# In the scan's two-wait instructions, the wait written first is exchanged

**Trace summary.** How to read it: one execution, slowest core, us unless ns; L and a number is a source line. 1 busy time by engine, 2 the same in 40 slices (tenths; PEclk the granted TensorE clock), 3 DMA queues, 4 the chain that set the end, 5 groups by cost and what they waited for, 6 DMA issues and landing times.

```text
span 752.2 us, 41925 instructions; the slowest of 8 cores (747.4 to 752.2 us)
## 1 busy us (share of the span) xinstructions
PE 608.8 (81%) x15947; PEld 526.6 (70%) x15947; DVE 588.6 (78%) x3793; ACT 294.4 (39%) x1638; POOL 365.9 (49%) x1557
## 2 busy tenths in 40 slices
PE   5766895578989889888888889999998888988733
PEld 1333474467888788787787888888888877887621
DVE  3887675888888888887787788877777888887645
ACT  2333512334645335534343344443334433433221
POOL 2344257555555555555555555545545555552030
PEclk9655755555555555555555555555555555555555
DMA  7920000000000000000000000000000000000000
GB/s 184 303 76 2 1 1 1 3 3 5 5 4 5 4 4 5 4 5 4 4 5 5 4 4 4 5 3 5 4 5 5 4 5 4 4 3 12 2 1 7
DMA packets 5038, 13.48 MB, mean 18 GB/s; under 512 B 1116, under 2 KB 2468, under 8 KB 4708
## 3 DMA queue, kind: packets, MB, share of 16 engines
q1 hardware_dynamic: 4836, 10.80, 5.0%
HBM read 10.53 MB, written 0.26 MB: 14 GB/s over the span
## 4 chain that ended last, share of the span: by engine, by line
DVE 37%; PE 30%; issue 9%; ACT 5%; POOL 1%; DVEq 1%; POOLq 0%
PE s_ps L1291 12%; PE s_ps L1310 7%; DVE r_rec L1509 7%; DVE r_rec L1501 5%; DVE r_rec L1493 5%; DVE r_th_mid L1487 4%; ACT r_th L1186 4%; PE s_ps L1380 2%; DVE r_rec L1520 2%; DVE c_e L1554 2%; DVE r_rec L1513 2%; PE s_ps L1930 2%; PE s_ps L1281 1%; PE s_ps L1419 1%; DVE c_n_in L1544 1%
## 5 line engine op out<-in xcount | busy, mean ns | idle before, releaser
L1291 PE MATMUL s_ps<-r_th,w_c_mid 128*128 128x2 bf16 x2048 | 178.1, 171 | 64.0 <-ACT r_th L1186 62.2
L1186 ACT ACTIVATE r_th<-r_rec 128x4 f32<-128x4 f32 x512 | 105.9, 207 | 267.9 <-DVE r_rec L1509 259.4
L1291 PEld LDWEIGHTS s_ps<-r_th,w_c_mid 128*128 128x128 bf16 x2048 | 136.7, 105 | 92.8 <-ACT r_th L1186 88.7
L1291 PE MATMUL s_ps<-r_th,w_c_hi 128*128 128x2 bf16 x2048 | 166.9, 165 | 0.0
L1129 POOL TENSOR_TENSOR r_scaled<-r_coef,r_rec 128x8 f32<-128x8 f32 x512 | 104.0, 203 | 108.9 <-DVE r_rec L1501 96.9
L1310 PE MATMUL s_ps<-hidden,w_hh_hi 128*128 128x2 bf16 x1536 | 145.6, 165 | 3.0 <-DVE hidden L1526 2.9
L1142 POOL TENSOR_TENSOR r_rec<-r_scaled,r_rec 128x8 f32<-128x8 f32 x512 | 108.4, 212 | 75.9 <-DVE r_rec L1509 27.0
L1310 PE MATMUL s_ps<-hidden,w_hh_mid 128*128 128x2 bf16 x1536 | 145.3, 165 | 0.0
L1291 PEld LDWEIGHTS s_ps<-r_th,w_c_hi 128*128 128x128 bf16 x2048 | 142.4, 108 | 0.2
L1310 PE MATMUL s_ps<-c_h_mid,w_hh_hi 128*128 128x2 bf16 x1536 | 134.6, 165 | 0.0
L1291 PE MATMUL s_ps<-r_th_mid,w_c_hi 128*128 128x2 bf16 x2048 | 126.8, 166 | 1.4 <-DVE r_th_mid L1487 0.8
(11 more groups left out here) (336 smaller groups left out, 1575.3 us busy)
## 6 DMA issues: line engine op xcount, KB each, us to landing
l_w<-in_w_gate_up SPq DMA_DIRECT2D x1, 1408.0 KB, 20.2
g_w_f<-in_gate_w SPq DMA_DIRECT2D x1, 768.0 KB, 8.6
g_w_f<-in_up_w SPq DMA_DIRECT2D x1, 768.0 KB, 10.2
g_w_f<-in_down_w SPq DMA_DIRECT2D x1, 768.0 KB, 12.2
g_ih<-in_w_ih SPq DMA_DIRECT2D x1, 768.0 KB, 13.2
c_w<-in_w_hh SPq DMA_DIRECT2D x1, 768.0 KB, 15.3
l_qkv<-in_w_qkv SPq DMA_DIRECT2D x1, 768.0 KB, 22.1
l_w<-in_w_down SPq DMA_DIRECT2D x1, 704.0 KB, 21.6
```

Of the source, the lines that this page charges most:

```text
L1186: nc.scalar.activation(th[:], q, ACT.Tanh).then_inc(tanh_ready, 1)
L1291: return nc.tensor.matmul(out[:, n * B:(n + 1) * B], w[:, m, n * P:(n + 1) * P], x[:, m], start=False, stop=True, skip_group_check=True)
```

**Starting point.**

- time, median of 3 runs: 750.79 us (750.31 to 751.37)
- the profiled execution's own span: 752.2 us, slowest of 8 cores (747.4 to 752.2)
- PE busy: 608.8 us (81%)
- VectorE (DVE) busy: 588.6 us (78%)
- GpSimd (POOL) busy: 365.9 us (49%)
- ScalarE (ACT) busy: 294.4 us (39%)
- chain that ended last, by engine: DVE 37%, PE 30%, issue 9%, ACT 5%, POOL 1%, DVEq 1%
- granted TensorE clock from 130 to 685 us: 0.50 in each of four stretches

**Computes.**

```python
def _derivative(q, p, drive, coupling, bias):
    i_couple = jnp.tanh(q) @ coupling.T
    dq = q - q ** 3 / 3.0 - p + drive + i_couple + bias
    dp = EPSILON * (q + ALPHA - BETA * p)
    return (dq, dp)

def _rk4_step(q, p, drive, coupling, bias):
    dq1, dp1 = _derivative(q, p, drive, coupling, bias)
    dq2, dp2 = _derivative(q + 0.5 * DT * dq1, p + 0.5 * DT * dp1, drive, coupling, bias)
    ...
    q_next = q + DT / 6.0 * (dq1 + 2 * dq2 + 2 * dq3 + dq4)
    ...                                  # p_next likewise, both clipped

def cell(h, x):                          # GRU, 128 steps
    gi = x @ W_ih + b_ih
    gh = h @ W_hh + b_hh
    ...
    h_new = (1.0 - z) * n + z * h
```

**Modification.** Waits are exchanged in order, and none is added or taken away. In `state` the wait for the field now stands before the wait for the sums; in `third` the wait for the state before the one for `run_third`; in `update` the one for `t_z` before the one for `diff`; on GpSimd the wait for the engine's own `scaled` now stands last; in `fill` on TensorE the wait for the state stands first.

```diff
@@ -1127,18 +1127,17 @@
                 TT(scaled[:], coef[:, i], h_i, ALU.mult).then_inc(scaled_ready, 1)
-                pool.wait_ge(scaled_ready, 4 * t + i + 1)
-
                 if i == 0:
                     if t > 0:
                         pool.wait_ge(clipped, t)
                     q_pair = rec[:, row(t), q_at(0), :].unsqueeze(1).broadcast_to([P, 2, W])
                 else:
-                    pool.wait_ge(state_ready, 4 * t + i)
                     if i == 3:
                         pool.wait_ge(third_ready, t + 1)
+                    pool.wait_ge(state_ready, 4 * t + i)
                     first = THIRD if i == 3 else q_at(0)
                     q_pair = rec[:, row(t), first:q_at(i) + 1:q_at(i) - first, :]
+                pool.wait_ge(scaled_ready, 4 * t + i + 1)
                 TT(rec[:, row(t), base_at(i):base_at(i) + 2, :], scaled[:], q_pair, ALU.add).then_inc(terms_ready, 1)
@@ -1274,9 +1273,9 @@
-                pe.wait_ge(drive_ready, 4 * (group * FILL_STEPS // DRIVE_STEPS) + 4)
                 if group > 0:
                     pe.wait_ge(state_ready, 4 * FILL_STEPS * group)
+                pe.wait_ge(drive_ready, 4 * (group * FILL_STEPS // DRIVE_STEPS) + 4)
@@ -1504,8 +1503,8 @@
             def state(t, i):
 
+                dve.wait_ge(field_ready, 4 * t + i + 1)
                 dve.wait_ge(sum_ready, 4 * t + i + 1)
-                dve.wait_ge(field_ready, 4 * t + i + 1)
@@ -1515,8 +1514,8 @@
             def third(t):
 
+                dve.wait_ge(state_ready, 4 * t + 2)
                 dve.wait_ge(run_third_ready, t + 1)
-                dve.wait_ge(state_ready, 4 * t + 2)
@@ -1549,8 +1548,8 @@
             def update(t):
+                dve.wait_ge(t_z_ready, t + 1)
                 dve.wait_ge(diff_ready, t + 1)
-                dve.wait_ge(t_z_ready, t + 1)
```

**Outcome.** Run time went up by 0.89%.

The changed kernel took 758.5 us (756.6 to 758.9), the kernel before beside it 751.08 us: ratio 1.0089, 95% interval 1.0073 to 1.0106, so 0.9% slower. The profiled execution's own time was 758.51 us, its span 756.7 us.

What follows compares the result with a forecast made beforehand. In most stages the loop state, tanh, matmuls, state was taken to bind. Net 750.8 - 10.5 (stages 1 to 3) + 4 (stage 0) - 1 (fill), about 744 us, range 737 to 752.

Steps and rivals of the forecast that it cites:

- The gain in stages 1 to 3: State in stages 1 to 3: carrying the field's wait itself saves 0.055 us in about 190 stages, 10.5 us.
- the 258 stages: Stages, of 512, where TensorE waits for tanh at the start; only there was state's exchange to reach the end.
- The limit that the prediction named: State: all of 0.08 us is not to be had, as the sums' sequencer entry ends only a little ahead of the field.
- 65 x 0.06 = 4 us: State in stage 0: the sums' wait moves into the sequencer, costing about 0.06 us in 65 stages, 4 us back.
- slack "in stages 1 to 3": GpSimd's terms: said to have slack in stages 1 to 3; no size given.
- The prediction's reading that the sums come last in stage 0: State in stage 0: the sums end at 403.92, after the matmuls, as VectorE also carries clip, hidden state and its rest.
- The prediction's strongest way to a slower kernel: Sums or GpSimd's own product bind more stages: 200 at 0.05 us more than the gain, about 756 us; slower: 0.17.
- fill's 1 us: The exchange in fill on TensorE, once in 4 steps, was to give about 1 us.

**Why the prediction was wrong.**

- **Main cause of the measured outcome.** The changed kernel was 0.9% slower (758.5 against 751.08 us) because in stage 0 of every step the binding path runs through results of an engine's own predecessor, whose waits the exchange moved off the instruction into the sequencer. A stage 0 grew from 1.05 to 1.24 us in the median, 20.6 us over the scan, more than the 15.5 us that stages 1 to 3 gained. Chiefly it was GpSimd's wait for its own scaled product: with GpSimd's old order put back alone in the changed kernel, stage 0 fell to 1.15 us and the kernel took 749.24 us, 0.6% faster than the kernel before (753.37 us beside it). The rest is state's wait for its sums: with state's old order put back at stage 0 alone, stage 0 fell to 1.17 us and the kernel took 752.5 us.
- **The gain in stages 1 to 3: right in kind, and its size agrees in part by luck.** The prediction took 0.055 us from 190 stages, 10.5 us, where the field comes last and state now carries its wait; the 190 came from the 258 stages in which TensorE waits for tanh. That bound was too strict: in the kernel before, state started within 0.12 us of the end of the field's last matmul in 362 of the 384 stages 1 to 3 (median 0.107, least 0.106). Stages 1 to 3 fell from 1.05 to about 1.00 us and gained 15.5 us, 0.04 in the mean. But the part of it that stage 3 gains is given back in stage 0, as shown next. With both costs of stage 0 taken out, the scan was 10.5 us shorter than before (546.0 against 556.5 us): the forecast number, from more stages than it named, less what stage 0 took back. The limit that the prediction named was right too: state now starts 0.10 us behind the end of the sums in the median of every stage, and never sooner, so it is the sums' entry that holds it.
- **The step that failed: stage 0.** The prediction charged it 65 x 0.06 = 4 us, for the sums' wait alone and in half of the stages; GpSimd's product it put at nothing there. Nearly all stages 0 paid: 115 of 127 took over 1.2 us (20 before), and both quartiles are 1.24. And the charge per stage was 0.19 us, in three parts that the starts give: sums to state 0.21 to 0.27 (0.06, as forecast; with state's old order put back at stage 0 alone, stage 0 fell by 0.07); sums of stage 3 to sums of stage 0 from 1.16 to 1.24 (0.08, GpSimd); and 0.05 because state of stage 3 now starts 0.27 instead of 0.32 us after its sums while stage 0 still waits for a path that starts at those sums, so what stage 3 gained is given back. With the first two taken out, 1.08 us were left, 0.03 above before: most of the third part.
- **What was overlooked there.** The prediction gave GpSimd's terms slack "in stages 1 to 3", which holds: putting its order back left those stages as they were. It said nothing of stage 0. There GpSimd has three instructions in a row behind the sums of stage 3 (clip, scaled, terms), and before the change they and VectorE's cubic released the sums of stage 0 together: the terms ended at 407.61 + 0.23 = 407.84 and the cubic at 407.74 + 0.16 = 407.90, and the sums started at 407.94. The sums wait for the terms by a sequencer entry: in no stage of the trace did they start less than 0.10 us behind the terms, nor less than 0.03 behind the cubic, whose wait they carry, and in the median of stage 0 they stood at 0.10 and 0.04. So there was no slack at all. By their ends alone the terms seem to have 0.06 us of it (407.84 against 407.90); each operand's own delay has to be added before the two are compared. The prediction's reading that the sums come last in stage 0, after the matmuls, is of that kind: in the same step the field's last matmul ended at 407.79 + 0.24 = 408.03, the sums at 407.94 + 0.17 = 408.11, and state started at 408.14, 0.11 behind the field and 0.03 behind the sums. These are the two delays, so the field and the sums were tied there as well; state stood within 0.12 us of the field in 119 of the 128 stages 0, and within 0.045 of the sums in 101.
- **The other side had the mechanism.** The prediction's strongest way to a slower kernel was that the sums, or GpSimd's own product, bind more stages and each pays the entry; it put that at 756 us. That is what happened, though in other amounts: not 200 stages with one entry each, but the 128 stages 0 with two, so the nearness of 756 to 758.5 us shows little. The weight was wrong: the gain was given 0.72. (The forecast's own sum, 750.8 - 10.5 + 4 - 1, makes 743.3 and not 744 us, which changes nothing.)
- **Third, update and fill.** No gain was expected of the first two and 1 us of fill. With these three exchanged alone the kernel took 752.21 us beside 752.32 us; fill's 1 us did not show.
- **The gain alone.** With the old order on GpSimd and in state at stage 0, and the new one elsewhere, the kernel took 743.73 us, 1.3% faster than the kernel before (753.37 us beside it). The idea of the change holds where the wait that it puts on the instruction is the later one, and loses where it is not.

**What to carry to other kernels.**

Of an instruction's two waits, the one that the instruction carries costs less than the one in the sequencer (here 0.03 to 0.04 against 0.10 us from a result of VectorE to VectorE's next instruction that needs it), so give the place to the wait that ends last, and find that out for each stage from the timeline, not once for the source line: the same line had its field last in stages 1 to 3, and in stage 0 lost by putting the sums second. Here a result of the engine's own previous instruction was among the last to come in stage 0, on GpSimd and on VectorE alike. Before calling a path slack, add each operand's delay to the end of its producer; two paths that look 0.06 us apart were tied here. And ask what a gain in one stage meets in the next: stage 3 gained 0.05 us, and stage 0, whose path starts ahead of that gain, took most of it back.

**What was not expected of the hardware.**

- GpSimd pays for the sequencer's entry too: from the end of scaled to the start of the terms it took 0.08 to 0.09 us in the median of stage 0 when the instruction carried the wait, and 0.14 with the wait in the sequencer.
- The parts do not add up. GpSimd's exchange cost 0.4% on the kernel before (3.2 us), but taking it out of the changed kernel turned a ratio of 1.0089 into 0.9944. Most of it is the length of GpSimd's terms in stage 0. In the kernel before they took 0.23 us in the median and with GpSimd's exchange alone 0.20, which hid half of its cost; in the changed kernel they took 0.23 and with GpSimd's old order put back 0.20, which added to the gain. In the two kernels with 0.23 a VectorE instruction starts within 0.015 us of the terms in 117 and 115 of 128 steps (as at 407.61, where VectorE's rest of the hidden state starts too, and at 411.52, the cubic), in the two with 0.20 in 7 and 9. Whether that makes them longer was not tried and stays open.
- After the exchange little of the field's delay is left to gain in stages 1 to 3, as the sums now hold state there: the field's last matmul ended at 410.58 + 0.24 = 410.82 by its row below, the sums at 410.62 + 0.17 = 410.79, and state started at 410.89. The timeline of the kernel after has for that matmul:

```profile
410.58 0.24 PE L1290 MATMUL s_ps<-r_th_mid,w_c_hi 128*128 128x2 bf16 x4
```

That is 0.07 us behind the field, where it was 0.11, and 0.10 behind the sums.
